# A two-layer perceiver decoder on one core: GpSimd's queue left to gathers and scatters, the rotary attention's engine orders rewritten, and a shorter inverse square root

## The diff under test

1. POOL's stream keeps only the gathers and scatters. `iota128` is loaded by SP ahead of the expert weights; `x` goes to `x_rows` tile by tile from ACT, next to the stores of `xn_rows`; q1, k1 and v1 are loaded by SP behind the weights of the last expert, when all 64 one-hot matrices have been built. The clearing and the drain come first, before any wait.
2. The rotary attention has an order of its own on PE, DVE and ACT. On PE, a tile's output projection comes before the next tile's scores and not behind them; the turn of q and k comes behind it; the routing of a tile runs one tile later than before. The copy of the attention result moves from DVE to ACT. On DVE the order is that of `step_`.
3. The inverse root is one integer step and three rounds of two operations.

```diff
-        def inverse_roots(dve, var, half, root, step):
-            nc.vector.tensor_single_scalar(half.bitcast(I32), var.bitcast(I32), 1, ALU.logical_shift_right)
...
+        def inverse_root(dve, var, root, step):
+            nc.vector.tensor_scalar(root.bitcast(I32), var.bitcast(I32), -0.5, SEED, ALU.mult, ALU.add)
+            for share in SHARES:
+                dve.drain()
+                nc.vector.scalar_tensor_tensor(step, root, var, root, ALU.mult, ALU.mult)
+                dve.drain()
+                nc.vector.scalar_tensor_tensor(root, step, 3.0 * share * share, root, ALU.subtract, ALU.mult)
             dve.drain()
...
+            def rotary():                                  # PE
+                turn_xn()
+                queries_keys(True)
+                taken = c.proj.value()
+                project("v", True)
+                turned = rest_keys(taken)
+                turn_xn()
+                scores(turned)
+                pe.wait_ge(s_w[st.loads["out"]], 16)
+                for i in range(TILES - 1):
+                    queries_keys()
+                    taken = c.proj.value()
+                    values()
+                    project("v")
+                    project_out()
+                    turned = rest_keys(taken)
+                    if i >= 2:
+                        positions_in_experts(pe, c)
+                    if i == 1:
+                        pe.wait_ge(s_w["tables1"], 16 * TABLES1)
+                    if i >= 1:
+                        rows = turn_rows(pe, c, i - 1)
+                    if i + 2 < TILES:
+                        turn_xn()
+                    scores(turned)
+                    if i >= 1:
+                        choice_logits(pe, c, rows)
+                rows = turn_rows(pe, c, TILES - 2)
+                values()
+                positions_in_experts(pe, c)
+                choice_logits(pe, c, rows)
+                project_out()
+                positions_in_experts(pe, c)
...
+                def step_(i, places=True, rows=True, ahead=True):      # DVE
+                    shift_scores()
+                    if places:
+                        take_choice_logits(dve, c)
+                    turn_probs()
+                    first()
+                    if rows:
+                        normalise_rows(dve, i - 1)
+                    if places:
+                        choose_experts(dve, c, i - 2)
+                    for half_ in range(2):
+                        add_to_x(i, half_)
+                    if ahead:
+                        layernorm_measured(dve, i + 2)
+                    if places:
+                        take_places(dve, c, i - 2)
...
+                shift_scores()                                         # DVE, the end
+                take_choice_logits(dve, c)
+                normalise_rows(dve, TILES - 2)
+                turn_probs()
+                choose_experts(dve, c, TILES - 3)
+                take_places(dve, c, TILES - 3)
...
+                def step_(places=True, rows=True, ahead=True):         # ACT
+                    exps()
+                    if places:
+                        choice_exp()
+                    take_out()
+                    for to in (v, qT, kT):
+                        act_take(act, c, to[:, 0:D])
+                    if rows:
+                        take_rows()
+                    if ahead:
+                        take_xn()
...
             act.dma_start(xn_d[bass.ds(i * P, P), :], xr).then_inc(s_xn_d, 16)
+            act.dma_start(x_d[bass.ds(i * P, P), :], x[:, bass.ds(i * D, D)]).then_inc(s_x_d, 16)
...
-            pool.wait_ge(s_end["attn0"], 1)
-            pool.dma_start(iota128, t["iota128"]).then_inc(s_w["iota128"], 16)
-            pool.dma_start(x_d.rearrange("(t p) d -> p t d", p=P), x.rearrange("p (t d) -> p t d", t=TILES)).then_inc(s_x_d, 16)
-            load(wk1, "k1", HD // P, s_w["k1"])
-            load(wv1, "v1", KD, s_w["v1"])
-            pool.wait_ge(s_xn_d, 16 * TILES)
-            pool.wait_ge(s_routed, 1)
-            load(wq1, "q1", KD, s_w["q1"])
-            pool.wait_ge(s_x_d, 16)
             nc.gpsimd.memset(zero, 0.0)
             pool.drain()
+            pool.wait_ge(s_xn_d, 16 * TILES)
...
             gather(2, 0)
+            pool.wait_ge(s_x_d, 16 * TILES)
             eight(0, False)
...
+            sp.dma_start(iota128, t["iota128"]).then_inc(s_w["iota128"], 16)
...
+            sp.wait_ge(s_onehot, EXPERTS)
+            load(wq1, "q1", KD, s_w["q1"])
+            load(wk1, "k1", HD // P, s_w["k1"])
+            load(wv1, "v1", KD, s_w["v1"])
             sp.wait_ge(s_scatter, 16 * EXPERTS)
```

More of the change, by code:

```diff
@@ L505, in tile @@
                     rest_values()
-                turned = second(turned_rows=turned_rows if route is not None and st.rope else None)
+                turned = second()
                 if rest:
@@ L540, in attention_pe @@
                 slot_positions(pe, c)
[L541 to L550, removed]
                 return
@@ L854, in layernorm @@
             dve.drain()
-            inverse_roots(dve, var, half, root, step)
+            inverse_root(dve, var, root, step)
             written()
@@ L1075, in softmax @@
                 nc.vector.transpose(pT, s).then_inc(s_pt, 1)
+            def softmax(i, between=lambda: None, after=lambda: None):
+                shift_scores(i)
+                between()
+                turn_probs(i)
                 after()
@@ L1577, in exps, with rotary, take_out @@
                     nc.scalar.activation(restp, restp, ACT.Exp).then_inc(s_e, 1)
+            def rotary():
+                own = [a.rearrange("p b (k n) -> p b k n", n=S) for a in (
+                    psum[:, SCORE * BANK:(SCORE + SEQS) * BANK].rearrange("p (b n) -> p b n", b=SEQS)[:, :, 0:st.chunks * S],)][0]
+                def take_out():
+                    c.vals.add(st.rows)
+                    wait(act, s_o, c.vals.value())
+                    nc.scalar.copy(oT[:, 0:D].rearrange("p (k b n) -> p b k n", b=SEQS, n=S), own).then_inc(s_o_ready, 1)
+                def step_(places=True, rows=True, ahead=True):
[9 more added lines that the diff above has]
+                        take_xn()
+                c.vals.add(TILES * (xattn0.rows + attn0.rows))
+                take_xn()
+                for to in (v, qT, kT):
+                    act_take(act, c, to[:, 0:D])
+                take_xn()
+                step_(False, False)
+                step_(False)
+                with rounds(act, TILES - 4, [(c.tp, st.per_tp), (c.sm, 1), (c.route, 1), (c.vals, st.rows)]):
+                    step_()
+                step_(ahead=False)
+                exps()
+                choice_exp()
+                take_rows()
+                take_out()
+                choice_exp()
+            if st.rope:
+                rotary()
+                return
             take_xn()
```

142 lines of the change are left out of this document (47 added, 95 removed).

## The computation

```python
x = x + L0_xattn(layernorm(x), ctx)   # 16 heads of 64, causal over the context
x = x + L0_attn(layernorm(x))         # 16 heads of 64, causal, gated by sigmoid(x @ w_gate.T)
x = x + L0_ffn(layernorm(x))          # 64 experts, each token goes to its 8 best, silu(gate) * up, down
x = x + L1_xattn(layernorm(x), ctx)   # 16 heads of 64 over all 257 context rows
x = x + L1_attn(layernorm(x))         # 16 heads of 32, rotary q and k, distance slopes added to the scores
x = x + L1_ffn(layernorm(x))          # 8 experts, each token goes to its 2 best, one matrix each
# layernorm: (x - mean) / sqrt(var + 1e-5)
# rotary:    t * cos + stack([-t[1::2], t[::2]]) * sin
```

## Where the time went without the edit

| What | Value |
|---|---|
| Median of three runs | 2374.94 us |
| The profiled execution | 2374.14 us, of which its span is 2372.3 us |
| PE busy | 92% of the span, mean granted clock 0.961 |
| DVE, ACT, POOL busy | 46%, 14%, 10% |
| DMA | 329.17 MB, mean 139 GB/s |
| First cross-attention, gated attention, routing | 0 to 657 us |
| 64 experts | 657 to 1252 us |
| Second cross-attention | 1252 to 2015 us |
| Rotary attention with routing | 2015 to 2243 us |
| 8 experts and the end | 2243 to 2372 us |

### Profiler output for the unedited kernel

How to read it: one execution, slowest core, us unless ns; L and a number is a source line. 1 busy time by engine, 2 the same in 40 slices (tenths; PEclk the granted TensorE clock), 3 DMA queues, 4 the chain that set the end, 5 groups by cost and what they waited for, 6 DMA issues and landing times. The chain is left out here.

```text
span 2372.3 us, 48554 instructions
## 1 busy us (share of the span) xinstructions
PE 2191.2 (92%) x19151; PEld 1646.7 (69%) x19151; DVE 1103.1 (46%) x3114; ACT 343.1 (14%) x799; POOL 247.1 (10%) x303
## 2 busy tenths in 40 slices
PE   6999999999759999999996999999999999788798
PEld 5887778888548888888874676676676666455443
DVE  3666334544534444444434455454454453556523
ACT  0000011111101111111111222122222221111010
POOL 0000000000014333433330000000000000000102
PEclk8999999999869999999998999999999999989799
DMA  7223620000269999999974221211212213400134
GB/s 253 69 71 104 197 85 6 9 4 5 77 224 334 334 317 329 333 331 333 329 224 144 102 85 35 102 66 53 93 37 82 84 35 125 186 19 19 43 119 150
DMA packets 83182, 329.17 MB, mean 139 GB/s; under 512 B 10928, under 2 KB 11568, under 8 KB 73745
## 3 DMA queue, kind: packets, MB, share of 16 engines
q1 hardware_dynamic: 63216, 277.80, 32.6%
q0 software_dynamic: 18720, 47.96, 7.6%
q10 hardware_dynamic: 1152, 2.10, 0.2%
HBM read 278.04 MB, written 51.18 MB: 139 GB/s over the span
## 5 line engine op out<-in xcount | busy, mean ns | idle before, releaser
L596 PEld LDWEIGHTS psum<-work,arena 128*128 128x128 f32 x3072 | 355.2, 193 | 31.7 <-issue 30.8
L596 PE MATMUL psum<-work,arena 128*128 128x128 f32 x3072 | 355.8, 276 | 1.4 <-ACT work L1633 1.4
L385 PEld LDWEIGHTS psum<-work,arena 128*128 128x128 f32 x2560 | 295.5, 196 | 8.8 <-issue 7.6
L385 PE MATMUL psum<-work,arena 128*128 128x128 f32 x2560 | 297.0, 279 | 3.3 <-DMA arena<-in_q 1.7
L671 PE MATMUL psum<-work,arena 128*128 128x257 f32 x1024 | 233.9, 382 | 0.8 <-DVE arena L1317 0.8
L694 PE MATMUL psum<-work 128*128 128x512 f32 x512 | 225.7, 594 | 6.0 <-ACT work L1526 5.3
L1526 ACT COPY work<-psum 128x512 f32<-128x512 f32 (+1 forms) x214 | 113.0, 553 | 815.7 <-PE psum L296 704.6
L391 PE MATMUL psum<-arena,work 128*128 128x512 f32 x448 | 210.3, 623 | 22.0 <-DVE small L966 11.4
L1767 POOL TENSOR_TENSOR small<-small 128x1 f32<-128x1 f32 x136 | 74.1, 545 | 1408.5 <-issue 924.8
L671 PEld LDWEIGHTS psum<-work,arena 128*128 128x128 f32 x1024 | 190.7, 191 | 27.9 <-issue 1.2
L604 PE MATMUL psum<-arena,work 128*128 128x512 f32 x384 | 182.1, 611 | 2.0 <-DVE work L1268 2.0
(11 more groups left out here) (219 smaller groups left out, 2208.0 us busy)
## 6 DMA issues: line engine op xcount, KB each, us to landing
arena<-in_experts SPq DMA_DIRECT2D x64, 2304.0 KB, 9.9
expert_rows<-work SPq DMA_DIRECT2D x8, 2304.0 KB, 9.1
work<-in_ctxT SPq DMA_DIRECT2D x32, 514.0 KB, 4.2
work<-in_ctx SPq DMA_DIRECT2D x32, 512.0 KB, 3.7
work<-in_ctx_tail SPq DMA_DIRECT2D x32, 450.0 KB, 3.3
arena<-in_experts SPq DMA_DIRECT2D x8, 1024.0 KB, 17.6
arena<-in_qkv SPq DMA_DIRECT2D x1, 6144.0 KB, 19.3
work<-expert_rows SPq DMA_DIRECT2D x21, 256.0 KB, 2.7
```

What stands on the lines that cost most here:

```text
L385: done = nc.tensor.matmul(to[:, n * P:(n + 1) * P], w[:, j, at:at + P], src[:, j * P:(j + 1) * P], start=(j == 0), stop=(j == KD - 1))
L596: done = nc.tensor.matmul(to[:, n * P:(n + 1) * P], w[:, at:at + P], xgT[e % 2][:, j * P:(j + 1) * P], start=(j == 0), stop=(j == KD - 1))
```

## On the chip

Faster: a run takes 1.7% less time than it did.

| What | Before | After |
|---|---|---|
| Median on the same chip, four runs each | 2373.84 us | 2333.0 us (2328.55 to 2334.24) |
| Ratio, 95% interval | | 0.9825, 0.9808 to 0.9842 |
| Span of the profiled execution | 2372.3 us | 2332.3 us |
| Mean granted clock | 0.961 | 0.968 |

The change takes 40.8 us off the median and 40.0 off the profiled span; I had forecast 48.6. The time lies in the range, and 7 us above the forecast of 2326.

What follows compares the result with a forecast made beforehand. PE was taken to bound the kernel, busy 92% of the span, so gains lie where it waits or runs at half clock. Terms of -16.0, +3.0, -25.9, -5.4 and -4.3 sum to -48.6, forecasting 2326 us, range 2315 to 2341.

Steps and rivals of the forecast that it cites:

- GpSimd's queue: Start of the experts: POOL's drain waits for its own load of q1; without that, 16.0 us less.
- Loads at the end of the experts: End of the expert stage: q1, k1 and v1 slow the last scatters, 3.0 us more, between 0 and 5.5.
- Rotary, first to last scores: Rotary attention, seven steps: PE sets the pace, 141.0 us plus 4.5 of late instructions, 25.9 us less than 171.4.
- End of the rotary attention: From last scores to the turn of the last rows: output projection leaves, norms shorten, PE waits 2.1; 5.4 us less.
- Inverse root, elsewhere: Layer norms PE waits for: 0.71 us less on each of six waits, 4.3 us less.
- POOL's pause is its own: Rival, start of the experts: the 15.5 us belong to the first small addition; 3 us in place of 16, 2339; 8%.
- The rule of the Trainium skill: GpSimd's queue: engines share 16 DMA engines, another issuer saves only issue time; 3.8 us in place of 16.0, forecast 2338.
- a last scatter that lands within 6 us of the last copy: Sign, end of the experts: the last scatter should land within 6 us of the last down projection's copy or so.
- The traffic did not move as a whole: Rival, expert stage: the 6 MB delay scatters or x's return their whole 20 us, not 3; 2343; 6%.
- I keep half, 4.5: Rotary scores: of 8.9 us in which PE waited for no one, read as late instructions, 4.5 remain.
- DVE does not set the pace: Rival, rotary attention: DVE's step grows to 24 us by its waits, giving 13.4 instead of 25.9; 2338; 12%.
- the ring does not run in series: Rival, rotary attention: PE's 20.6 and DVE's 15.7 us add up to 36.3 a tile, slower, 2434; 4%.

Runs made afterwards that it cites:

- drain_first: The kernel before with POOL's clearing and drain moved ahead of its loads, which stay in POOL's queue: ratio 0.9991, 2.1 us less.
- early_loads: The changed kernel with q1, k1 and v1 loaded by SP at the start of the expert stage: ratio 0.9815, beside 0.9817 for the changed kernel.
- early_loads4: The changed kernel with q1, k1 and v1 loaded by SP once four one-hot matrices are built: ratio 0.9824 to the kernel before.
- loop_pe: The changed kernel with PE's four middle rotary steps as a hardware loop, not written out: ratio 0.9804 to the kernel before.
- only_root: The kernel before with only the new inverse root, one integer step and three rounds of two operations: ratio 0.9964, 8.5 us less.

## Looking back

### Why the prediction was right, and where it was wrong

| Term | Forecast, us | Profiles of before and after, us |
|---|---|---|
| GpSimd's queue | -16.0 | -16.2 |
| Loads at the end of the experts | +3.0 | +4.1 (21.71 - 18.88 + 1.23 of the layer norm) |
| Rotary, first to last scores | -25.9 | -17.3 (171.4 to 154.1) |
| End of the rotary attention | -5.4 | -4.5 (29.80 to 25.35) |
| Inverse root, elsewhere | -4.3 | -4.7 (2.2 before the experts, 1.2, 1.3) |
| Last turn to the end | 0 | -2.1 (129.1 to 127.0) |
| The 64 experts | 0 | +0.7 (558.9 to 559.6) |
| Sum | -48.6 | -40.0 |

**GpSimd's queue.** The size was right and the first reason, the drain, is shown by `drain_first`. But I missed the second: the gathers would have waited for the loads in any case. I also named q1 alone, whose 19.0 us are mostly a wait behind k1 and v1. "In the new stream no load is under way when the drain runs" was the lesser half; that no load stands ahead of the gathers in their queue is what gains the rest, some 12 of the 16 (PE's wait of 11.97 us in `drain_first`). So the number came out by a reason that was half of it. The rival in which POOL's pause is its own falls with POOL's row at 661.89.

The rule of the Trainium skill that the prediction weighs (DMA: Bandwidth & Descriptors, "Issuing engines are not separate DMA queues") gave 3.8 for this term; 16.2 were measured. `early_loads` shows what is right in it: the engines are shared, and 6 MB from SP's queue doubled a gather's time. What decides here is what stands ahead in the gathers' own queue, of which that section says nothing.

**Loads at the end.** Right within the bounds, 4.1 against 3.0, and 1.9 to 5.2 by `early_loads4` and the three profiles of the changed kernel. What I said would show it, a last scatter that lands within 6 us of the last copy, did not come: it lands 10.5 us behind (1238.5, the copy ending at 1227.95). The traffic did not move as a whole, as the rival had it: of its 20 us at most some 5 reach PE, since the scatters ahead of the last ones are late beside PE's work.

**Rotary attention: the step that failed.** "I take these as instructions arriving late behind the dense small matmuls; the new order spreads those evenly, and I keep half, 4.5." PE's sum at full clock was right: `loop_pe` needs 144.0 with gaps of 1.29, 1.82 and 0.61 us, which leaves 140.3 against my 141.0. DVE does not set the pace, and the ring does not run in series. But the gaps did not halve with an even spread: they come where the instruction stream runs dry, and the seven steps bring 17 blocks of instructions, as many as before the change. They cost 1.02 + 1.23 + 1.75 us, and 1.73 more in the last scores, 5.7 together, where 8.9 had been and I kept 4.5. And I priced a gap by its own length. Behind three of them a projection ran in part at the lower clock, 1.70 + 2.89 + 1.70 = 6.3 us more. 5.7 + 6.3 = 12.0 of the 13.1 by which 154.1 exceeds 141.0. So of the 8.6 us that this term fell short, 1.2 are gaps that I priced too low, 6.3 the lower clock behind them, which I put at nothing, and 1.1 the rest. The rows for this were there: the earlier trace rows show q and k at 8.73 behind a wait of 2.59 us, and the earlier trace rows the output projection at 6.12. I let the first go with that wait, counted the second to the tail, and did not ask what the gaps of the earlier trace rows do to the projections behind them.

**End and root.** Both right within 1 us, the root in part by luck: its 2.2 us before the experts are less than the 4.9 by which the same place differs among profiles with the old root. The 2.1 us behind the last turn I had not counted, and they made up for some of what the rotary term lacked: `only_root` alone has 1.7 of them. The first projections there took 9.94 us before and 8.56 after, at a mixed clock.

**The expert stage** is a source of chance: 558.8 to 560.4 us in the three profiles of the changed kernel, 566.6 in `loop_pe`, which changes nothing in it, and 567.2 in `drain_first`, with up to three gathers late, the longest by 4.3 us, at experts that change from one execution to the next.

### What to carry to other kernels

A DMA queue is a queue: keep large loads out of the one that carries small transfers somebody waits for, whatever the share of the DMA engines, and put them where those engines are idle. GpSimd's drain, too, waited here for the loads that GpSimd had issued. Price an idle gap of PE by the projection behind it as well as by its own length, and put steps of many small matmuls into a loop, so that their instructions are fetched once; here that was worth 7.7 us of the rotary scores in one pair of profiles and 3.1 in another, out of 2330.

### What was not expected of the hardware

The gaps between these scores that have no releaser are instruction fetches: seven written-out steps brought 17 blocks of 16 KB and three to four gaps of 1.0 to 1.8 us; with four of the steps in a loop there were 10 blocks and gaps of 1.29 us ahead of it, 1.82 in its first pass and 0.61 behind it.

What stays open is when such a gap lowers the clock. The same 1.02 us were followed by v at 5.40 us in one profile of the changed kernel and at 3.70 in another, and the same 1.82 us by q and k at 7.11 in one version and 9.34 in the other. No run tells what decides.
